# An attention and two-layer FFN kernel: inner attention regrouped by four heads, score and filling banks redistributed, first loads and first norms moved

## What was changed

- Inner attention: steps of two pairs of heads alternate. One value call serves two steps (four heads): for each head a matmul of 32 value columns for the lower half, one for the upper half and one of 32 ones, into three banks, four heads side by side in the columns of the array. The denominators then lie as the values do; the copies, logarithms and scalings go over 128 partitions.
- Banks: one pair of score banks in place of two (a step's scores wait for the exponential of the step before); of the freed pair one bank takes the denominators and one is a third filling bank.
- The FFN's first norms and transposes are spread over the last two blocks, every fourth step, with two load buffers that lie in the memory of the block inputs; their loads start after the projections of the last block but one.
- Start: the transposed input, `wq` and `wk` are stored in the order in which they are loaded, so that a row is long; the residual rows are loaded after `wq`; the block that loaded constants and zeroed rows ahead of the kernel is merged into the first stage.

```diff
         def load_x(b):
             if b >= 2:
                 g.wait_ge(f_done, unit_done("Q", b - 2, 7))
-            g.dma_start(xT[:, b % 2, :, :], dr["residT"][:, b * 512:(b + 1) * 512]
-                        .rearrange("(c p) j -> p c j", p=128)).then_inc(x_in[b % 2], 16)
+            g.dma_start(xT[:, b % 2, :, :], dr["residT"][b, :, :, :]).then_inc(x_in[b % 2], 16)
...
 
         load_x(0)
-        g.dma_start(wk_s[:, :, 0:128], dr["wk"][:, :, 0:128]).then_inc(wk_in[0], 16)
-        g.dma_start(wq_s[:, :, 0:256], dr["wq"][:, :, 0:256]).then_inc(wq_in[0], 16)
+        g.dma_start(wk_s[:, 0, :, :], dr["wk"][:, 0, :, :]).then_inc(wk_in[0], 16)
+        g.dma_start(wq_s[:, 0:2, :, :], dr["wq"][:, 0:2, :, :]).then_inc(wq_in[0], 16)
         g.memset(ones[:, :], 1.0).then_inc(ones_set, 1)
         g.dma_start(wv_s[:, :, :], dr["wv"]).then_inc(wv_in, 16)
-        g.dma_start(wk_s[:, :, 128:512], dr["wk"][:, :, 128:512]).then_inc(wk_in[1], 16)
-        g.dma_start(wq_s[:, :, 256:512], dr["wq"][:, :, 256:512]).then_inc(wq_in[1], 16)
+        g.dma_start(wk_s[:, 1:4, :, :], dr["wk"][:, 1:4, :, :]).then_inc(wk_in[1], 16)
...
     def on_sync(sy, after):
+        sy.wait_ge(wq_in[2], 16)
         sy.dma_start(bo_s[:, :], dr["bout"]).then_inc(bo_in, 16)
...
     for tb in range(NQB):
         start.append(len(steps))
-        for p in range(4):
+        for j in range(2):
             for s in range(5 if tb else 3):
-                steps.append((tb, p, s))
+                steps += [(tb, 2 * j, s), (tb, 2 * j + 1, s)]
...
     for i in range(8):
-        parts.setdefault(start[NQB - 1] + 2 * i + 3, []).append((("H", 0, i), 0, 1))
+        parts.setdefault(start[NQB - 2] + 4 * i + 6, []).append((("H", 0, i), 0, 1))
...
+    ps_s = ps[0][0]
+    z_bank = [ps[1][0][:, :], ps[1][1][:, :], ps[0][1][:, 0, :]]
+    f_bank = [ps[2][0][:, :], ps[2][1][:, :], ps[0][1][:, 1, :]]
 
...
+    group_last = [start[tb] // 2 + (j + 1) * n_st(tb) - 1 for tb in range(NQB) for j in range(2)]
+    group_end = {2 * r + 3: gi for gi, r in enumerate(group_last)}
     last_units = [("W", NQB - 1, i) for i in range(8)]
     order = first_units + [u for it in sorted(units) for u in units[it]] + last_units
     unit_no = {u: i for i, u in enumerate(order)}
 
+    n_main = len(order) - len(last_units)
+    bank_no = [n % 3 if n < n_main else (n - n_main) % 2 for n in range(len(order))]
+    used = lambda n: [m for m in range(n) if bank_no[m] == bank_no[n]]
+
 
...
         for tb in range(NQB):
-            if tb == NQB - 1:
-                sy.wait_ge(f_out, out_of("IB", tb, 7))
-                sy.wait_ge(f_done, unit_done("V", tb, 3))
+            if tb == NQB - 2:
+                sy.wait_ge(rot_done, 8 * (tb + 1))
+                sy.wait_ge(f_done, max(unit_done("V", tb, 3), unit_done("QK", tb, 7)))
                 for i in range(4):
                     sy.wait_ge(x_out[i], 32)
                 after.load_first(sy)
             if tb + 2 < NQB:
                 load_x(sy, tb + 2)
                 load_tab(tb + 2)
+            if tb >= NQB - 2:
+                for n in ((2, 3), (6, 7))[tb - NQB + 2]:
+                    after.load_h(sy, n)
             if tb >= 1:
                 for i in range(4):
                     t0 = 1 + (4 * (tb - 1) + i) * 128
+                    if tb == NQB - 2 and i in (1, 2):
+                        after.load_h(sy, 3 + i)
                     sy.wait_ge(f_out, out_of("W", tb - 1, 2 * i + 1))
                     sy.dma_start(x_out_d[t0:t0 + 128, :], xr[:, i, :]).then_inc(x_out[i], 16)
             if tb >= 1:
                 for i in range(4):
                     load_res(tb, i)
+            if tb == NQB - 1:
+                sy.wait_ge(f_out, out_of("IB", tb, 7))
+                for n in range(2):
+                    after.load_y(sy, n)
...
         def scores(g):
             tb, p, s = steps[g]
-            if g >= 2:
-                t.wait_ge(e_done, g - 1)
+            if g >= 1:
+                t.wait_ge(e_done, g)
             if s == 0:
                 t.wait_ge(f_out, max(out_of("IB", tb, p), out_of("IB", tb, p + 4)))
...
                 for h in range(2):
-                    t.matmul(ps_s[g % 2][:, h, c0:c0 + w],
+                    t.matmul(ps_s[:, h, c0:c0 + w],
...
-        def values(g):
-            tb, p, s = steps[g]
-            pi = 4 * tb + p
-            t.wait_ge(e_done, g + 1)
+        def values(r):
+            tb, p, s = steps[2 * r]
+            gi, j = 2 * tb + p // 2, p // 2
+            t.wait_ge(e_done, 2 * r + 2)
             if s == 0:
                 t.wait_ge(ones_set, 1)
                 t.wait_ge(f_out, out_of("V", tb, 3))
-                if pi >= 1:
-                    t.wait_ge(z_copied, 2 * pi)
-                elif before:
+                if gi == 0 and before:
                     before.value_banks_free(t)
-            for n, (k, q0, w, _m, _a) in enumerate(p2_step_parts(tb, s)):
-                c0 = p2_column(tb, s, n, q0)
-                for h in range(2):
-                    inst = t.matmul(ps_z[h][:, q0:q0 + w],
-                                    vt[:, key_tile(tb, k), p, h * 64:h * 64 + 128],
-                                    pt[:, g % 4, h, c0:c0 + w], start=(s == 0 and n == 0),
-                                    stop=(s == n_st(tb) - 1), skip_group_check=True)
+            for half in range(3):
+                if s == 0 and gi >= 1:
+                    if half < 2:
+                        t.wait_ge(z_copied, 2 * (gi - 1) + half + 1)
+                    else:
+                        t.wait_ge(den_ln, gi)
+                for n, (k, q0, w, _m, _a) in enumerate(p2_step_parts(tb, s)):
+                    c0 = p2_column(tb, s, n, q0)
+                    for h in range(4):
+                        d0 = (4 * j + h) * 64 + half * 32
+                        inst = t.matmul(z_bank[half][h * 32:h * 32 + 32, q0:q0 + w],
+                                        vt[:, key_tile(tb, k), d0:d0 + 32] if half < 2
+                                        else ones[:, :],
+                                        pt[:, (2 * r + h // 2) % 4, h % 2, c0:c0 + w],
+                                        start=(s == 0 and n == 0), stop=(s == n_st(tb) - 1),
+                                        skip_group_check=True)
...
-        for it in range(last_it + 1):
+        for it in range(NG + 2):
             if it < NG:
                 scores(it)
+            if it >= 3 and it % 2 == 1:
+                values(it // 2 - 1)
             for u, c0, c1 in parts.get(it, []):
                 unit(*u, c0, c1)
-            for g in pv_at.get(it, []):
-                values(g)
...
-        def den(pi):
-            s.wait_ge(z_copied, 2 * (pi + 1))
-            if pi >= 1:
-                s.wait_ge(zt_done, 2 * pi)
-            s.activation(rd[0:64, :], zc[64:128, 0, :], AF.Ln).then_inc(den_ln, 1)
-            s.activation(rd[64:128, :], zc[0:64, 1, :], AF.Ln).then_inc(den_ln, 1)
-            s.wait_ge(den_ln, 2 * (pi + 1))
+        def den(gi):
+            s.wait_ge(pv_done, group_last[gi] + 1)
+            if gi >= 1:
+                s.wait_ge(zt_done, 2 * gi)
+            s.activation(rd[:, :], z_bank[2], AF.Ln).then_inc(den_ln, 1)
+            s.wait_ge(den_ln, gi + 1)
             s.activation(rd[:, :], rd[:, :], AF.Exp, scale=-1.0).then_inc(den_inv, 1)
...
-        for it in range(last_it + 4):
+        for it in range(NG + 2):
             if it < NG:
                 tb, p, si = steps[it]
                 lo = p2_first_col(tb, si)
                 s.wait_ge(s_done, it + 1)
                 if it >= 4:
-                    s.wait_ge(pv_done, it - 3)
-                s.activation(pt[:, it % 4, :, lo:512], ps_s[it % 2][:, :, lo:512], AF.Exp,
-                             scale=8.0).then_inc(e_done, 1)
+                    s.wait_ge(pv_done, it // 2 - 1)
+                s.activation(pt[:, it % 4, :, lo:512], ps_s[:, :, lo:512], AF.Exp, scale=8.0
+                             ).then_inc(e_done, 1)
...
-        def z_copy(pi):
-            v.wait_ge(pv_done, pair_last[pi] + 1)
-            if pi >= 1:
-                v.wait_ge(zt_done, 2 * pi)
-            for h in range(2):
-                v.tensor_copy(zc[:, h, :], ps_z[h][:, :]).then_inc(z_copied, 1)
-
-        def z_scale(pi):
-            tb, p = pi // 4, pi % 4
-            v.wait_ge(den_inv, pi + 1)
+        def z_copy(gi):
+            v.wait_ge(pv_done, group_last[gi] + 1)
+            if gi >= 1:
+                v.wait_ge(zt_done, 2 * gi)
+            for half in range(2):
+                v.tensor_copy(zc[:, half, :], z_bank[half]).then_inc(z_copied, 1)
+
+        def z_scale(gi):
+            tb, j = gi // 2, gi % 2
+            v.wait_ge(den_inv, gi + 1)
             if tb >= 2:
                 v.wait_ge(f_done, unit_done("W", tb - 2, 7))
-            v.tensor_tensor(zt[0:64, tb % 2, p, :], zc[0:64, 0, :], rd[0:64, :], ALU.mult
-                            ).then_inc(zt_done, 1)
```

(188 more changed lines are left out.)

25 lines of the change are left out of this document (12 added, 13 removed).

## What the kernel has to compute

```python
x = resid                                            # (8, 4096, 1024)
x = layernorm(x + outer_attention(x))                # causal, 16 heads of 64, 8 key groups
y = x
for l in range(2):
    h = shift_token(y)                               # second half of the columns, one token late
    q, k, v = split(h @ wqkv[l])                     # 8 heads of 64
    q, k = rotary_xpos(l2norm(q) * qs[l], l2norm(k) * ksc[l])
    y = y + local_attention(q, k, v) @ wo[l]         # window 512, one block of keys back
    h = layernorm(shift_token(y)) * lg[l] + lb[l]
    a, g = split(h @ w1[l] + b1[l])
    y = y + (a * gelu(g)) @ w2[l] + b2[l]
x = layernorm(x + y)
```

## Where the time went without the edit

| | |
|---|---|
| time, median of 3 runs | 4384.45 us (4383.15 to 4488.54) |
| the profiled execution: its time, and its span on the slowest core | 4395.27 us, 4393.7 us |
| cores, shortest to longest | 4368.7 to 4393.7 us |
| busy in the span: PE, ScalarE, VectorE, GpSimd | 3970.6, 2151.6, 1636.0, 980.5 us |

### Profiler output for the unedited kernel

The page is one execution under the profiler, slowest core; times in us unless marked ns, Lnnn a source line. Parts: engine busy times, 40 slices in busy tenths (PEclk is TensorE's granted clock), DMA queues, the critical chain, the costliest instruction groups (busy, mean ns, idle before and its releaser), DMA issues. The chain is left out here.

```text
span 4393.7 us, 77145 instructions; the slowest of 8 cores (4368.7 to 4393.7 us)
## 1 busy us (share of the span) xinstructions
PE 3970.6 (90%) x25792; PEld 1651.5 (38%) x25792; DVE 1636.0 (37%) x2581; ACT 2151.6 (49%) x3041; POOL 980.5 (22%) x855
## 2 busy tenths in 40 slices
PE   5999999999987988679999999968886799999999
PEld 2333333222223333234444444423332344444444
DVE  1432222121116566542323232236665426252623
ACT  1578899999993555432313232125564313132310
POOL 1000000000006444212111111144452123232322
PEclk9999999999998899889999999979998899999999
DMA  6121111101212232466555555432224665565542
GB/s 105 42 60 46 49 49 21 40 11 40 50 53 97 82 102 84 124 152 101 149 77 144 82 130 84 109 99 78 89 95 130 146 116 170 82 169 82 156 75 87
DMA packets 221266, 401.30 MB, mean 91 GB/s; under 512 B 53088, under 2 KB 100320, under 8 KB 220768
## 3 DMA queue, kind: packets, MB, share of 16 engines
q0 software_dynamic: 71808, 124.81, 19.5%
q1 hardware_dynamic: 149088, 271.56, 19.2%
HBM read 420.15 MB, written 100.93 MB: 119 GB/s over the span
## 5 line engine op out<-in xcount | busy, mean ns | idle before, releaser
L446 ACT ACTIVATE a_pt<-ps_s 128x1024 bf16<-128x1024 f32 (+1 forms) x1088 | 1037.2, 998 | 164.3 <-PE ps_s L377 92.4
L1436 PE MATMUL ps_s<-mem_b,mem_a 128*128 128x512 bf16 x3712 | 827.1, 381 | 5.8 <-DMA mem_a<-w 5.7
L1436 PEld LDWEIGHTS ps_s<-mem_b,mem_a 128*128 128x128 bf16 x3712 | 364.2, 98 | 447.4 <-issue 16.0
L1008 ACT ACTIVATE b_pt<-ps_s 128x1024 bf16<-128x1024 f32 (+1 forms) x304 | 305.9, 1008 | 339.7 <-PE ps_s L923 338.2
L371 PE MATMUL ps_s<-a_qt,a_kt 64*128 64x512 bf16 (+3 forms) x2304 | 418.6, 368 | 54.9 <-ACT a_pt L446 51.0
L1542 ACT ACTIVATE c_glu<-ps_s,small 128x512 f32<-128x512 f32 x224 | 153.4, 687 | 589.1 <-PE ps_s L1436 589.0
L1279 POOL DMA_DIRECT2D mem_a<-w x344 | 182.7, 535 | 1058.6 <-PE ps_s L1436 759.4
L1608 DVE SCALAR_TENSOR_TENSOR c_h<-ps_s,small,c_glu 128x512 bf16<-128x512 f32 (+1 forms) x240 | 180.3, 751 | 629.1 <-PE ps_s L1436 579.0
L1436 PE MATMUL ps_z<-mem_b,mem_a 128*128 128x512 bf16 x1792 | 406.0, 380 | 0.0
L1449 PE MATMUL ps_s<-c_w,c_h 128*128 128x512 bf16 x1760 | 386.1, 379 | 0.0
L398 PE MATMUL ps_z<-a_pt,a_vt 128*32 128x512 bf16 (+3 forms) x4608 | 328.8, 367 | 0.4
(11 more groups left out here) (126 smaller groups left out, 4571.8 us busy)
## 6 DMA issues: line engine op xcount, KB each, us to landing
mem_a<-w POOLq DMA_DIRECT2D x344, 256.0 KB, 4.7
b_xr<-x SPq DMA_DIRECT2D x64, 512.0 KB, 8.5
x<-b_xr SPq DMA_DIRECT2D x64, 512.0 KB, 2.8
mem_c<-x SPq DMA_DIRECT2D x128, 256.0 KB, 5.2
c_y<-x SPq DMA_DIRECT2D x64, 512.0 KB, 5.0
a_y<-resid SPq DMA_DIRECT2D x32, 512.0 KB, 8.0
x<-a_y SPq DMA_DIRECT2D x32, 512.0 KB, 2.9
mem_b<-xT SPq DMA_DIRECT2D x32, 512.0 KB, 9.0
```

The costliest lines, as they stand in the source:

```text
L446: s.activation(pt[:, it % 4, :, lo:512], ps_s[it % 2][:, :, lo:512], AF.Exp, scale=0.125).then_inc(e_done, 1)
L1008: s.activation(pt[:, it % 4, :, lo:512], ps_s[it % 2][:, :, lo:512], AF.Exp, scale=8.0).then_inc(e_done, 1)
L1436: inst = t.matmul(ps[n % 6][:, :], w1_s[:, w % NW, c, :], hn[:, c, h * 512:(h + 1) * 512], start=(c == 0), stop=(c == NC - 1))
```

## Measured

The edit saved 3.4% of the run time.

The changed kernel takes 4237.36 us (median of four executions) where the kernel before takes 4386.39 us in the same runs: ratio 0.9661, 95% interval 0.9639 to 0.9683, about 149 us.

What follows compares the result with a forecast made beforehand. TensorE was taken to bound ordinary blocks, and norms with late loads the last ones. Last blocks -100 us, start -18, ordinary blocks -25, crowded VectorE +15: sum -128, about 4256; predicted 4255 us, range 4190 to 4315.

Steps and rivals of the forecast that it cites:

- Ordinary blocks: Inner attention, ordinary blocks: fewer value passes save about 2 us of 62, twelve times, -25 us.
- The passes term: Ordinary blocks: three 32-column passes replace four 128-column ones, about 2 us of 62, twelve times: -25 us.
- TensorE sets the pace: Ordinary blocks of the inner attention: TensorE, busy 53.84 us in a 62 us block, was taken as the limit.
- The last blocks: Last inner attention block of each layer: norms begun one block earlier, 66 us where 117 passed; two layers, -100 us.
- the price of the block that receives the norms: Block before the last: the moved norms crowd VectorE, 39.25 us busy; +15 us in all.
- the loads would leave the chain: Last block: starting norms one block earlier takes their loads off the chain, where one load took 11.86 us.
- The last block, estimated at 45 us: Last block: 20 exponentials, 20.4 us, plus about 1.2 us a step and two or three norms; reload and store follow.
- The single score pair: Rival: held scores cost 8 us in each of 14 blocks; with last blocks still waiting, about 4400 us; no separate chance.
- The start: Kernel start: longer rows and the dropped opening block bring the first eight matmuls forward by about 18 us.

## Review

### Why the prediction was right in its time and wrong in its terms

Main cause: the third filling bank. In the inner attention TensorE fills spare PSUM banks, between the attention steps, with the projections of the next block and the output of the last one. With two such banks it stood for 8.2 us of each 62 us block, mostly until VectorE or ScalarE had emptied one; with three it is idle for 2.0 us and the block takes 54.9 us. The kernel before, given only the third bank and the single score pair that frees it, took 4288.3 us in place of 4386 (ratio 0.978) and 55.5 us for such a block; the changed kernel put back to two filling banks took 4288.8 us, and 59.9 us for such a block. So the bank brings 97 of the 149 us when it comes first and 51 when it comes last; in an ordinary block it brings most of the gain either way (6.6 or 5.0 of 7.2 us).

Times by the traces, in us (from first exponential to first exponential, the last block to the end of its last one; medians of the 8 cores; last blocks first layer / second layer). "Banks alone" is the kernel before with one score pair and three filling banks, "two banks" the changed kernel with two filling banks, "norms back" the changed kernel with the FFN's first norms and their loads back in the last block:

| | before | banks alone | changed, two banks | changed, norms back | changed |
|---|---|---|---|---|---|
| to the first exponential of the kernel | 64.1 | 64.7 | 40.1 | 40.6 | 39.5 |
| an ordinary block, second layer | 62.1 | 55.5 | 59.9 | 54.9 | 54.9 |
| last block but one | 63.5 / 62.1 | 55.4 / 55.5 | 77.7 / 78.4 | 54.8 / 54.9 | 80.7 / 83.5 |
| last block | 92.7 / 91.9 | 89.6 / 88.8 | 54.5 / 53.8 | 86.7 / 86.9 | 58.4 / 56.2 |

Point by point:

- The time, 4255 us with 4190 to 4315, held (4237 us), but by luck: two errors nearly cancel. By the same traces the first six blocks of each layer gave together 87 us where 25 were forecast, the last two 31 where 85 were, the start 24.6 where 18 were.
- Ordinary blocks, forecast -2 us each and -25 in all, from fewer passes of the value matmuls: they gave 7 us each. The passes term was read rightly (the value matmuls take 10.2 us of TensorE before and 7.7 after). The step that failed is that this was the only term: 62 us with 53.84 busy was read as "TensorE sets the pace", and the 8 us beside it were not asked about. They were waits for filling banks, the very part of the change (a third bank) that the sum left out. With the third bank there, the regrouping shortens an ordinary block by only 0.6 us (55.5 to 54.9); with two banks by 2.2 (62.1 to 59.9).
- The Trainium skill, in "Perfetto Trace Analysis", section "Identifying Performance Opportunities", says that the same gap repeating on the engine that should be saturated can mean too few buffers in SBUF or PSUM. The trace agrees: 8.2 us of gap in every block, 2.0 with one more bank.
- The last blocks, forecast -100 us less 15 for the block before: with the norms back in the last block alone the kernel took 4239 to 4244 us against 4235 to 4240, so the move is worth a few microseconds. The step that failed is the price of the block that receives the norms: it was charged 7.5 us a layer and paid 26 to 29 (80.7 and 83.5 for 54.9). With the norms' arithmetic cut to a small part it took 67.1 and 65.5 us, so 14 to 18 us of it are the work itself; with the loads cut to an eighth it took as long as before. What makes up the other 11 to 12 us was not separated.
- That the loads would leave the chain held in the main. With the norms back TensorE stands once for 28.0 us in the last block, while VectorE waits 26.5 for a load; in the changed kernel the longest wait there is 6.0 us in the second layer and 7.6 in the first, at a load that comes late. The last block, estimated at 45 us from 20 exponentials of 1.02 us and 1.2 us a step, took 56 to 58; this wait is part of the difference.
- The load is late by its place and by what shares the DMA engines, not by its bytes: cut to an eighth it still took 14.02 us, the whole one 14.22. It is issued behind four 512 KB reloads, the last of which waits for a store of 8.59 us, and weight loads take half of the DMA engines' time beside it. Which of these weighs more was not tested. The Trainium skill, in "DMA: Bandwidth & Descriptors", section "Queues, rings and completion order", says that each DMA engine takes the descriptors of one queue in order; the trace agrees (the load, issued at 3247.5 us, has its first packet at 3256.9, as the reloads ahead of it run out).
- The single score pair, the way in which the time could have ended above: measured alone it costs 0.27% (12 us) and nothing in an ordinary block (62.0 us); TensorE waits there for an exponential for 1.0 us in all, and for 0.5 in the changed kernel.
- The start, forecast -18 us: it gave 24.6 (64.1 to 39.5 us to the first exponential). The first load is issued 11.3 us earlier, which is the dropped block; from that issue to the first matmul it takes 14.4 us in place of 24.2 on the slowest cores. The rest of the gain, 4 to 5 us, lies between that matmul and the first exponential. How much of this is the longer rows and how much the later residual loads was not separated.

The parts add up in this order: banks 97 us (measured alone), start 24.6 (trace), regrouping about 24 (4288.3 with the banks alone, less 4239.7 with all but the norms, less the start), norms a few. The 24 us of the regrouping lie mostly in the first block of each layer (45 to 40 us), the ordinary blocks (0.6 each) and the last one (2 to 3 each). In another order the shares are others: with two banks all the rest together brings 98 us.

### What to carry to other kernels

When an engine is "busy 87%" in a stage that repeats, list what ends its remaining gaps before pricing anything else: here a PSUM bank taken from a double buffer that hid little was worth 97 us by itself and 51 as the last part added, while the regrouping that saved matmul passes added some 24 on top of it. Work moved out of a hollow stage is paid where it lands, in the order of each engine's program, so charge the receiving block with the waits between the engines and not only with busy time. A load counts as early only if nothing that waits stands ahead of it in the program that issues it, and its buffer is free. Shares of a gain are told with the order in which the parts were added.

### What the runs showed of the hardware that was not expected

- The value matmuls of four heads side by side (192 of 32 columns in place of 64 of 128) take 7.7 us a block in place of 10.2 from start to start, a quarter less, as the three passes for four say; the busy time of their records hardly shows it (12.3 us in place of 12.6), since the records overlap.
- A load of an eighth of the bytes landed no sooner (14.02 against 14.22 us) when it stood behind 2 MB of reloads on its queue, with weights on another queue taking 49.2% of the DMA engines' time in that stretch.
- The granted clock in the last block before was 0.73 of full speed, where TensorE was busy 41.82 of 89.10 us; with the norms spread it was 0.82 in the last block (37.70 of 56.20 us busy), and in the block before it 0.88 (64.35 of 83.80) where it had been 0.97 (55.64 of 63.90). The busy time of a block did not fix its clock: with two filling banks the last block had 0.73 again, with TensorE busy for 39.90 of 54.10 us.
